# Searching one of a head's two lists past the eighth number, with second lists in PSUM and an earlier exponential

**Profiler page.** One profiled execution on the slowest core, in us unless ns is written; L12 is line 12 of the kernel. 1 busy time (PEld: TensorE's weight loads), 2 busy tenths in 40 slices (PEclk: granted clock), 3 DMA queues, 4 the chain that ended last, 5 costly groups with the idle time before them and its releaser, 6 DMA issues. The chain is left out here.

```text
span 3485.9 us, 89044 instructions
## 1 busy us (share of the span) xinstructions
PE 3177.1 (91%) x31284; PEld 2734.8 (78%) x31284; DVE 2930.3 (84%) x12717; ACT 2138.0 (61%) x4475; POOL 1892.0 (54%) x1758
## 2 busy tenths in 40 slices
PE   5999999983499999999999999999999999999998
PEld 3666666642488888888888888888888888888887
DVE  5666666655999999999999999999999999999942
ACT  3444444421777777667667776677667667777762
POOL 1333333332566666655566666666555566666652
PEclk9999999996699999998889999999999888999988
DMA  2111111103433333333333333333433333333332
GB/s 65 49 55 55 55 47 50 50 31 121 151 126 120 120 113 107 126 115 107 107 107 124 126 122 122 120 107 110 130 109 107 108 108 126 129 121 119 118 122 87
DMA packets 132311, 356.71 MB, mean 102 GB/s; under 512 B 13865, under 2 KB 61609, under 8 KB 129452
## 3 DMA queue, kind: packets, MB, share of 16 engines
q1 hardware_dynamic: 131868, 351.03, 31.2%
HBM read 309.01 MB, written 25.17 MB: 96 GB/s over the span
## 5 line engine op out<-in xcount | busy, mean ns | idle before, releaser
L1215 PE MATMUL b_ps_a<-b_wup,b_hid 128*128 128x256 f32 x4096 | 955.7, 379 | 0.0
L1204 PE MATMUL b_ps_h<-b_xT_hi,b_wd_split 128*128 128x256 f32 x4096 | 936.0, 312 | 20.1 <-ACT b_hid L1363 20.0
L1031 POOL TENSOR_TENSOR b_hid<-b_hid,b_gates 128x512 f32<-128x512 f32 x512 | 741.0, 1447 | 194.7 <-ACT b_hid L1363 194.5
L1215 PEld LDWEIGHTS b_ps_a<-b_wup,b_hid 128*128 128x128 f32 x4096 | 743.7, 190 | 83.9
L1204 PEld LDWEIGHTS b_ps_h<-b_xT_hi,b_wd_split 128*128 128x128 f32 x4096 | 706.7, 201 | 36.0 <-issue 25.5
L1342 ACT ACTIVATE b_ohq<-b_q_no,b_minus_qid 80x128 f16<-80x128 f16 x2048 | 648.1, 390 | 1.0
L1204 PE MATMUL b_ps_h<-b_xT_lo,b_wd_split 128*128 128x256 f32 x2048 | 598.8, 292 | 0.0
L1129 PE MATMUL b_ps_s<-b_ohr,b_ohq 80*128 80x32 f16 x16384 | 451.9, 185 | 102.7 <-issue 61.5
L1363 ACT ACTIVATE b_hid<-b_ps_h 128x512 f32<-128x512 f32 x512 | 304.2, 594 | 372.6 <-PE b_ps_h L1204 372.6
L1129 PEld LDWEIGHTS b_ps_s<-b_ohr,b_ohq 80*128 80x128 f16 x16384 | 443.3, 102 | 111.4 <-issue 67.8
L1046 POOL TENSOR_TENSOR b_ohq<-b_qT 80x640 f16<-80x640 f16 (+1 forms) x416 | 518.5, 1247 | 0.0
(11 more groups left out here) (198 smaller groups left out, 5532.8 us busy)
## 6 DMA issues: line engine op xcount, KB each, us to landing
b_wd_split<-wd_parts SPq DMA_DIRECT2D x512, 512.0 KB, 4.0
a_keysh<-a_key SPq DMA_DIRECT2D x16, 896.0 KB, 5.4
a_x<-in_x SPq DMA_DIRECT2D x16, 512.0 KB, 5.0
x_between<-a_y SPq DMA_DIRECT2D x16, 512.0 KB, 3.2
b_x<-x_between SPq DMA_DIRECT2D x32, 256.0 KB, 2.8
wd_parts<-b_wd_split SPq DMA_DIRECT2D x16, 512.0 KB, 3.3
b_x1t<-x_between SPq DMA_DIRECT2D x32, 256.0 KB, 5.3
out<-b_y SPq DMA_DIRECT2D x32, 256.0 KB, 5.5
```

What stands on the lines that cost most here:

```text
L1031: G.tensor_tensor(hid[:, p % 4, :, :], hid[:, p % 4, :, :], gates[:, 2 * p:2 * p + 2, :], ALU.mult).then_inc(mix_done, 1)
L1204: mm = T.matmul(hbank[p % 2][:, j * C:(j + 1) * C], a, c, start=i == 0, stop=i == len(parts) - 1)
L1215: mm = T.matmul(abank[:, t * D:(t + 1) * D], hid[:, p % 4, j, t * P:(t + 1) * P], wup[:, 2 * p + j, :], start=p == 0 and j == 0 and t == 0 ...
```

**Starting point.**

- median of 3 runs: 3490.08 us (3481.93 to 3491.2)
- profiled execution, its own time: 3487.67 us
- span of the profile: 3485.9 us
- PE busy: 3177.1 us, 91%
- DVE busy: 2930.3 us, 84%
- ACT busy: 2138.0 us, 61%
- POOL busy: 1892.0 us, 54%
- granted clock, whole run: 0.901
- granted clock, 2038.5 to 2055.4 us (queries, scores, first gates): 1.00
- granted clock, 2055.4 to 2068.4 us (rest of the gates): 0.57
- granted clock, 2068.4 to 2071.0 us (first down projections): 0.51
- granted clock, 2071.0 to 2112.0 us (down and up projections): 1.00

**Task.**

```python
q1, q2 = (q[..., :DQ_HALF], q[..., DQ_HALF:])
s1 = jnp.einsum('bshd,nd->bshn', q1, K1)
s2 = jnp.einsum('bshd,nd->bshn', q2, K2)
v1, i1 = jax.lax.top_k(s1, TOPK)          # TOPK = 10
v2, i2 = jax.lax.top_k(s2, TOPK)
all_scores = (v1[..., :, None] + v2[..., None, :]).reshape(B, S, N_HEADS, TOPK * TOPK)
all_indices = (i1[..., :, None] * N_SQRT + i2[..., None, :]).reshape(B, S, N_HEADS, TOPK * TOPK)
vals, best = jax.lax.top_k(all_scores, TOPK)
expert_idx = jnp.take_along_axis(all_indices, best, axis=-1)
w_down = W_down[expert_idx]
w_up = W_up[expert_idx]
scores = jax.nn.softmax(vals, axis=-1)
h = jnp.einsum('bsd,bshkd->bshk', x, w_down)
h = jax.nn.gelu(h, approximate=False) * scores
out = jnp.einsum('bshk,bshkd->bsd', h, w_up)
```

**Change tried.** Three things change in the experts' phase.

- Both lists of a head are still searched for their first eight. Then VectorE compares, for each head, the first list's largest plus the second's third with the first list's eighth plus the second's largest. Where the former is at least as large, the second list is searched further, otherwise the first: its scores are copied over the first list's by a predicated copy, and the strike-out, the maxima and their places are done on one list of 64 a head instead of two. The ninth and tenth numbers are then put where they belong, and the other list's ones are set to a very small number. First rounds of both halves of a chunk now come before the second rounds.
- The second lists' maxima, the largest pair and the pairs' sums lie in two PSUM banks that TensorE also writes (turned inputs and picks, sums of picks and turned gates), with waits to go with it; the values of the best pairs have a tile of their own. The cast of the places becomes a reduction over an axis of one.
- ScalarE does the exponential (with the load of its table and of the one for Gelu behind it) before the queries' copies, not after the scores'.

```diff
-    val = sb("b_val", [P, NT, LISTS, 16], F32)
+    first_val = sb("b_first_val", [P, NT * HEADS, 16], F32)
...
+    second_val = mbank[0][:, 0:NT * HEADS * 16].rearrange("p (l k) -> p l k", k=16)
+    largest = mbank[0][:, NT * HEADS * 16:NT * HEADS * 17].unsqueeze(2)
+    cand = mbank[1][:, 0:NT * HEADS * NPAIR].rearrange("p (l c) -> p l c", c=NPAIR)
+    other_end, chosen = (mbank[1][:, NT * HEADS * (NPAIR + i):NT * HEADS * (NPAIR + i + 1)].unsqueeze(2) for i in range(2))
...
+    def val(t, l):
+        return (first_val, second_val)[l % 2][:, t * HEADS + l // 2, :]
...
         def turn_x(m):
             pe.wait_ge(norm_done[0], m + 1)
             pe.wait_ge(consts_in, 16 * N_CONSTS)
+            if m:
+                pe.wait_ge(shift_done, m)
             if m >= 2:
                 pe.wait_ge(eid_done, m - 1)
-            elif m:
-                pe.wait_ge(xT_done, m)
...
                 keep_gate_parts(m + 1)
+            if has(m + 2):
+                soften(m + 2)
             if has(m + 3):
                 queries(m + 3)
...
                 scores(m + 3)
-            if has(m + 2):
-                soften(m + 2)
...
         def lists_first(m, t):
             dve.wait_ge(score_done, 4 * m + 3 + t)
+            dve.wait_ge(xT_done, m + 1)
...
+        def choose(m):
+            s = score.rearrange("p t (h s) n -> p (t h) s n", s=2)
+            for t in range(NT):
+                dve.wait_ge(lists_done[t], 5 * m + 2)
+            if m:
+                dve.wait_ge(gateT_done, m)
+            V.tensor_tensor(end[:, :, :], first_val[:, :, 0:1], second_val[:, :, 2:3], ALU.add)
+            V.tensor_tensor(other_end, first_val[:, :, 7:8], second_val[:, :, 0:1], ALU.add)
+            V.tensor_reduce(first_val[:, :, 8:16], first_val[:, :, 0:8].unsqueeze(3), AX.X, ALU.max).then_inc(choice_done, 1)
+            dve.wait_ge(choice_done, 4 * m + 1)
+            V.tensor_tensor(chosen, end[:, :, :], other_end, ALU.is_ge)
+            V.tensor_tensor(absent[:, 0, :, :], end[:, :, :], other_end, ALU.is_ge)
+            V.tensor_tensor(absent[:, 1, :, :], end[:, :, :], other_end, ALU.is_lt).then_inc(choice_done, 1)
+            dve.wait_ge(choice_done, 4 * m + 2)
+            V.copy_predicated(first_val[:, :, 8:16], absent[:, 0, :, :].bitcast(mybir.dt.uint32).to_broadcast([P, NT * HEADS, 8]),
+                              second_val[:, :, 0:8])
+            V.copy_predicated(s[:, :, 0, :], chosen.bitcast(mybir.dt.uint32).to_broadcast([P, NT * HEADS, NSQ]),
+                              s[:, :, 1, :]).then_inc(choice_done, 1)
...
         def lists_rest(m, t):
-            src = lambda l: score[:, t, l, :]
-            dve.wait_ge(lists_done[t], 5 * m + 2)
-            for l in range(LISTS):
-                op = V.match_replace(src(l), val[:, t, l, 0:8], src(l), GONE)
+            src = lambda h: score[:, t, 2 * h, :]
+            dve.wait_ge(choice_done, 4 * m + 3)
+            for h in range(HEADS):
+                op = V.match_replace(src(h), val(t, 2 * h)[:, 8:16], src(h), GONE)
...
+        def place_rest(m):
+            i = idx.rearrange("p t (h s) k -> p (t h) s k", s=2)
+            for t in range(NT):
+                dve.wait_ge(lists_done[t], 5 * m + 5)
+            V.tensor_reduce(i[:, :, 0, 8:TOPK], i[:, :, 1, 8:TOPK].unsqueeze(3), AX.X, ALU.max)
+            for s, v in enumerate((first_val, second_val)):
+                op = V.scalar_tensor_tensor(v[:, :, 8:TOPK], absent[:, s, :, :].to_broadcast([P, NT * HEADS, TOPK - 8]), GONE,
+                                            second_val[:, :, 8:TOPK], ALU.mult, ALU.add)
+            op.then_inc(choice_done, 1)
...
         def mask(m):
-                op = V.tensor_copy(posf[:, :, t].rearrange("p (h k) -> p h k", h=HEADS)[:, :, 0:SURE],
-                                   pos[:, t * HEADS:(t + 1) * HEADS, 0:SURE])
+                op = V.tensor_reduce(posf[:, :, t].rearrange("p (h k) -> p h k", h=HEADS)[:, :, 0:SURE],
+                                     pos[:, t * HEADS:(t + 1) * HEADS, 0:SURE].unsqueeze(3), AX.X, ALU.max)
...
         def shift(m):
-                            top[:, :, SURE:SURE + 1].to_broadcast([P, NT * HEADS, TOPK]), ALU.subtract).then_inc(shift_done, 1)
+                            largest.to_broadcast([P, NT * HEADS, TOPK]), ALU.subtract).then_inc(shift_done, 1)
...
             if has(m + 2):
                 lists_first(m + 2, 0)
-            if has(m + 2):
+                lists_first(m + 2, 1)
+                choose(m + 2)
                 lists_rest(m + 2, 0)
-                lists_first(m + 2, 1)
                 lists_rest(m + 2, 1)
+                place_rest(m + 2)
                 pair_sums(m + 2)
```

**Outcome.** Faster: a run takes 1.6% less time than it did.

The changed kernel took 3434.18 us, the median of 4 runs (3430.47 to 3438.05), against 3490.64 us before in the same sessions (4 runs, 3481.93 to 3493.78). The ratio is 0.9842, its 95% interval 0.9821 to 0.9863: 1.6% faster.

The account below looks back on a forecast made before the run. The prediction took TensorE, busy 91% of the span, to bound the experts' phase. From 3490 us it took 41 for the gates' wait and 14 for the filling: 3435 us, 8 in 10 between 3395 and 3462.

Parts of the forecast that it names:

- The size of that term: Gate stage: TensorE's fourth group waits 1.32 us a chunk for ScalarE's first gates' copy; moving the exponential saves 41 us.
- Nothing is delayed there.: Ahead of the queries' copies: ScalarE is idle 5.10 us, so the exponential and two table loads, 3.1 us, fit.
- The lists are worth little in the steady part.: Experts' phase, steady chunks: work saved in VectorE's list search only lengthens VectorE's later wait.
- VectorE's saved work turns into a wait: Before the third block of one-hots: VectorE needs gates copied after the last down projection, so its wait grows.
- I forecast some 10: VectorE's lists, each chunk: some 10 us net saved, real only in the two passes filling the pipeline.
- the last of the three: Before VectorE's third block: it waits for the low and high gates, copied by ScalarE after the last down projection.
- VectorE nearly never holds TensorE up: Experts' phase, 1000 to 3300 us: VectorE waits 2.1 us a chunk for TensorE, nearly never the reverse.
- The filling, the step that was off: Two passes that fill the pipeline: VectorE's shorter list work saves 14 us for both.
- slow casts: Second-round lists: two casts of 1.7 us for 64 numbers each, far longer than needed, may get shorter.
- my premise, that TensorE waits for VectorE's product: Two filling passes: VectorE is busy and TensorE waits for its product, so VectorE's saving counts.
- The clock: Gate stage and after: if the granted clock stays high without the gap, about 1.2 us a chunk more, 37 us.
- My strongest objection: Down projections: denser gates extend the half clock some 5 us, costing 70 us, ending near 3505; slower by over 0.3%: 0.04.

**Why the prediction came out right, and where its terms missed.**

- **The main cause.** I forecast 3435 us (3395 to 3462), and 3434.18 was measured. What moved the time is the place of the exponential and of its two table loads. Before, these 3.1 us stood between ScalarE's copies of the scores and its first copy of gates. TensorE filled its three banks of gates and then stood still for 1.32 us in every pass until that copy was made. Moved alone into ScalarE's idle 5.10 us ahead of the queries' copies, with the lists as they were, the kernel took 3447.79 us against 3487.91: 40.1 of the 56 us. With one of the two loads left behind, 1.5 us of work instead of 3.1 ahead of that copy, it took 3439.26. With the search, the banks and the waits changed and the exponential left late it took 3477.51, 10.4 us less than before.
- **The size of that term.** I forecast 1.32 us for each of 31 passes, 41 us. The period fell by 1.65 us, 46.3 us over 28 passes. From ScalarE's first copy of scores to the end of its last copy of gates it was 20.66 us on average over the 28 passes and became 19.11, 1.55 less: the wait, and some 0.2 us in the matmuls that it had cut in two. The other 0.10 us lie between that end and the first Gelu (2.13, then 2.03 us), and they go with the clock, below.
- **"Nothing is delayed there."** I had said that the exponential fits into ScalarE's idle time ahead of the queries' copies. It holds in the steady part: from ScalarE's cast of the turned inputs to the first copy of scores it was 11.03 us before and after. In the filling it can fail: in the one trace with the exponential moved alone ScalarE waited 6.66 us for VectorE's numbers, in front of the queries' copies, and the first three passes took 6.3 us more than before. With the exponential just as early, Gelu's table load left late and VectorE's search just as long, there was no such wait and the three passes took 178.93 us, 0.1 less than before. The difference is that seven small operations of VectorE ran beside GpSimd's subtractions in the one and all but one of them ahead of them in the other (10.46 and 4.11 us).
- **"The lists are worth little in the steady part."** I had said that VectorE's saved work turns into a wait. With the exponential left late and only the search, the banks and the waits changed, the period was 80.18 us against 80.27 and TensorE's wait for the gates' copy stayed at 38.4 us. VectorE did save 10.3 us a pass from its first search to the mask (I forecast some 10), and 10.0 of it turned into a wait for GpSimd's numbers, a slower product and a wait for ScalarE's copy of the gates, which follows TensorE's last down projection. I had named only the last of the three. I had also said that VectorE nearly never holds TensorE up. It does, for 0.6 and 0.96 us in each pass ahead of its third and fourth blocks of one-hots, and both waits stayed.
- **The filling, the step that was off.** I forecast 14 us for the two passes that fill the pipeline, from VectorE's 10 us of work saved in each; the traces gave 6.1 us, and 5.9 with the lists changed alone. GpSimd was not in VectorE's way in the first of them, so there were no slow casts to save: from the input's cast to the end of VectorE's product of mask and pair numbers it was 48.5 us and became 44.1. Some 1.2 us of that was lost again, as TensorE may turn the next chunk's input only after VectorE has left the shared bank. It stood still for 29.55 us for that, and was still at the queries when the product was ready. In the second pass my premise, that TensorE waits for VectorE's product, did not hold. Before the change the product was ready 4.1 us before TensorE took it up; TensorE came late because it had stood still for 36.00 us for ScalarE's copy of the turned inputs. With the lists changed alone the product was ready 7.1 us ahead, so most of VectorE's saving there bought nothing. In the changed kernel seven small operations of VectorE in that pass ran beside GpSimd's subtractions for the down weights and took 10.46 us in place of 3.21, and ScalarE stood idle for 4.79 us for what came behind them.
- **The clock.** I left 37 us open for a clock that might stay high without the gap. It fell all the same: 0.57 before and 0.60 after in the last 13 us of the gate stage, and 0.51 and 0.50 in the first 2.6 us of the down projections, after a stage with two gaps left in it. But the stretch at the lower level got shorter, from 15.8 to 13.9 us a pass on average over the 28 passes, and reached 2.8 us into the down projections where it had reached 3.6. My strongest objection, that denser gates would stretch it by 5 us, had the sign wrong. Little came of it either way. The gates hardly feel the clock (96 matmuls took 2.56 us at the full clock and 128 took 3.57 us at half, 27 and 28 ns each). Behind them the first Gelu came 1.67 to 1.82 us after the last copy of gates in the five passes of all traces in which the lower clock ended within 2 us of the stage, and 2.15 us after it where it lasted over 3; on average that gave the 0.10 us above. What a higher clock saves in the second down projection is lost in its wait for the first Gelu, which grew from 18.4 to 24.3 us between 1000 and 3300 us.

Two errors of 5 to 8 us, one in each direction, cancelled in the sum. That the middle of the range was met to 1 us is luck; its terms were not met so closely.

**What to carry to other kernels.**

Look for the engine that evicts PSUM at the seam between two stages: what it does between the last copy of one and the first of the next delays the bound engine by what exceeds the banks' slack, and moving it, or half of it, into an idle stretch gives the whole wait back. Work saved on an engine beside the path is to be followed to its next wait before it is counted; here 200 us less of VectorE's work were worth 10 us. The filling of a pipeline needs a sum of its own, since neither the contention nor the order of arrival is that of the steady part, and small shifts in the order moved it by some 6 us here.

**What the runs showed of the hardware.**

- An operation on VectorE whose operands lie in SBUF took many times its length while GpSimd was at work, and the slot moved with the change: the cast of 64 numbers took 1705 ns on average (205 ns in the four casts with GpSimd idle) and its successor 238, but an operation on 16 numbers ahead of it took 1990 ns where it had taken 227. "SBUF — State Buffer" of the Trainium skill, section "SBUF: two separate sides", says that VectorE and GpSimd share a pair of ports as an exclusive lock and not as a split of bandwidth. The sizes of these waits, 1.5 and 1.8 us where most of GpSimd's instructions take 1.3 us, agree with it.
- With one of its two operands in PSUM such an operation was not held up: the subtraction over 160 numbers took 1842 ns with both in SBUF and 321 ns with one in PSUM, and GpSimd was at work during both, in 30 of 32 passes each. No run moved the operand alone.
- The same product of 128x4320 numbers took 2.41 us with GpSimd idle (in the filling), 3.38 us before, where GpSimd's own product of 128x512 numbers beside it took 2.80 us in place of some 1.3, and 7.08 us in the changed kernel, where GpSimd was busy from the product's start to its end (7.10 of 7.10 us). An operation that came earlier on its engine met another's work there, and paid for it with 3.7 us.
- A predicated copy of 1024 float32 numbers in each of 128 partitions took 1.35 us.
